# Moving two evictions of the input projection, and the convolution behind them, one step later

## What was changed

ScalarE takes both kinds of tiles of the input projection in the step after the one in which TensorE makes them. VectorE does the two further taps of the convolution, which read ScalarE's result and the same PSUM tile, two steps after instead of one, and frees the bank then. TensorE's order, the buffers and the order in which the banks are handed out stay as they were.

```diff
@@ ScalarE @@
-                if at_x(k) is not None:
-                    c, q = at_x(k)
+                if at_x(k - 1) is not None:
+                    c, q = at_x(k - 1)
                     ps, free = tile(("x", (c, q)))
                     if 16 * c + q >= 4:
                         s.wait_ge(ac_u, (16 * c + q - 4) // 2 + 1)
                     s.activation(cvt[:, q % 4 * CH:(q % 4 + 1) * CH], ps[:, 0:CH], AF.Identity,
                                  bias=cbias[:, q:q + 1], scale=cwt[:, q:q + 1]).then_inc(ac_tap, 1)
-                if at_r(k) is not None:
-                    c, q = at_r(k)
+                if at_r(k - 1) is not None:
+                    c, q = at_r(k - 1)
                     o = (16 * c + q) % RS * CH
                     ps, free = tile(("r", (c, q)))
@@ VectorE @@
-                if at_x(k - 1) is not None:
-                    c, q = at_x(k - 1)
+                if at_x(k - 2) is not None:
+                    c, q = at_x(k - 2)
                     n = c * 16 + q
                     ps, free = tile(("x", (c, q)))
                     sl = cvt[:, q % 4 * CH:(q % 4 + 1) * CH]
```

## The computation

```python
xn = layernorm(x)                                   # (4, 4096, 1024)
xc, res = split(xn @ W_in.T + b_in)                 # 2 x 2048 channels
u = silu(causal_conv(xc, conv_w, k=3) + conv_b)     # 3 taps in each channel
dlt, Bm, Cm = split(u @ W_x.T)                      # 64, 16, 16
delta = softplus(dlt @ W_dt.T + b_dt)
h[t] = exp(delta * A) * h[t-1] + delta * Bm * u     # 16 states a channel,
y[t] = (h[t] * Cm).sum(states)                      # reset every 256 tokens
mamba = (y * silu(res)) @ W_out.T + b_out
ffn = bitlinear(silu(bitlinear(xn, w_gate)) * bitlinear(xn, w_up), w_down)
out = x + mamba + ffn
```

## Where the time went without the edit

| quantity | before |
|---|---|
| time, median of 3 | 2620.49 us (2614.68 to 2673.71) |
| time of the profiled execution | 2617.98 us |
| its span, slowest core | 2616.4 us |
| busy: TensorE, ScalarE, VectorE, GpSimd | 70%, 71%, 66%, 55% |
| granted TensorE clock, this core | 0.857 |
| chain that ended last: TensorE, ScalarE, issue, VectorE, DMA | 27%, 25%, 16%, 11%, 10% |

### One profiled run, no edit

How to read it: one execution, slowest core, us unless ns; L and a number is a source line. 1 busy time by engine, 2 the same in 40 slices (tenths; PEclk the granted TensorE clock), 3 DMA queues, 4 the chain that set the end, 5 groups by cost and what they waited for, 6 DMA issues and landing times.

```text
span 2616.4 us, 46242 instructions; the slowest of 8 cores (2591.5 to 2616.4 us)
## 1 busy us (share of the span) xinstructions
PE 1834.1 (70%) x11276; PEld 1093.4 (42%) x11276; DVE 1737.8 (66%) x2091; ACT 1844.8 (71%) x3486; POOL 1436.6 (55%) x836
## 2 busy tenths in 40 slices
PE   1231554666545677587878887888798889799888
PEld 1221443343323344354545545554554554454434
DVE  3321677775556456787688767987797769879322
ACT  2256999987877768767686759776987879759211
POOL 0002455866687555764477436854675647867401
PEclk9565786688656898899979998999999999899999
DMA  5977664769566885465436472636544652483584
GB/s 132 277 240 247 188 187 137 224 199 270 149 177 206 247 259 177 132 212 176 152 102 190 149 218 63 210 114 204 169 127 134 206 192 97 135 259 112 163 280 149
DMA packets 331699, 474.93 MB, mean 182 GB/s; under 512 B 19699, under 2 KB 245235, under 8 KB 331381
## 3 DMA queue, kind: packets, MB, share of 16 engines
q1 hardware_dynamic: 331446, 471.97, 59.0%
HBM read 425.69 MB, written 46.20 MB: 180 GB/s over the span
## 4 chain that ended last, share of the span: by engine, by line
PE 27%; ACT 25%; issue 16%; DVE 11%; DMA 10%; POOL 6%; SPq 2%; ACTq 1%; DVEq 1%; POOLq 0%
ACT dAb L864 11%; PE psD L830 8%; DVE hbuf L1021 6%; PE psD L721 6%; PE psY L840 3%; PE psDB L701 3%; PE psD L762 3%; DMA gu<-w_inT 2%; POOL hC L1222 2%; ACT L893 2%; ACT guT L1003 2%; ACT L864 2%; DMA s_w<-guT 2%; PE psD L770 2%; DMA guT<-w_ffn 2%
## 5 line engine op out<-in xcount | busy, mean ns | idle before, releaser
L1222 POOL TENSOR_TENSOR hC<-hbuf,Cbc 128x1024 bf16<-128x1024 bf16 x512 | 1085.9, 2125 | 775.2 <-DVE hbuf L1021 572.4
L1021 DVE TENSOR_TENSOR_SCAN hbuf<-dAb,psDB 128x512 bf16<-128x512 bf16 x1024 | 1193.6, 1205 | 240.2 <-PE psDB L701 187.7
L864 ACT ACTIVATE dAb<-delta_t,alneg 128x255 bf16<-128x255 bf16 x2048 | 855.4, 494 | 2.7 <-ACT crow L943 0.6
L701 PE MATMUL psDB<-diagB,duT 128*128 128x256 bf16 x2048 | 429.2, 303 | 286.9 <-DVE hbuf L1021 245.8
L830 PE MATMUL psD<-wring,xqf 128*128 128x512 fp8e4 x2048 | 506.6, 395 | 72.9 <-DVE delta_t L1061 39.2
L840 PE MATMUL psY<-hC,eye 128*128 128x256 bf16 x2048 | 356.0, 303 | 33.2 <-DVE gated L1145 33.0
L701 PEld LDWEIGHTS psDB<-diagB,duT 128*128 128x128 bf16 x2048 | 198.0, 105 | 400.9 <-issue 355.8
L830 PEld LDWEIGHTS psD<-wring,xqf 128*128 128x128 bf16 x2048 | 198.9, 100 | 302.3 <-issue 121.4
L840 PEld LDWEIGHTS psY<-hC,eye 128*128 128x128 bf16 x2048 | 216.0, 108 | 137.6 <-issue 58.3
L721 PE MATMUL psD<-wring,guT 128*128 128x512 fp8e4 x1024 | 251.4, 393 | 17.0 <-DMA wring<-s_w 8.8
L762 PE MATMUL psD<-xnsc,wring 128*128 128x258 bf16 x1024 | 165.8, 314 | 123.1 <-DVEq L1078 65.5
(11 more groups left out here) (122 smaller groups left out, 1890.1 us busy)
## 6 DMA issues: line engine op xcount, KB each, us to landing
wring<-s_w SPq DMA_DIRECT2D x256, 512.0 KB, 6.4
guT<-w_ffn SPq DMA_DIRECT2D x192, 512.0 KB, 4.5
wring<-s_woutT SPq DMA_DIRECT2D x128, 512.0 KB, 7.0
wring<-s_winT SPq DMA_DIRECT2D x112, 512.0 KB, 6.5
gu<-w_inT SPq DMA_DIRECT2D x16, 1024.0 KB, 9.8
s_w<-guT SPq DMA_DIRECT2D x96, 128.0 KB, 4.7
xt<-xh SPq DMA_DIRECT2D x16, 512.0 KB, 6.8
s_winT<-wring SPq DMA_DIRECT2D x16, 512.0 KB, 11.2
```

Source lines behind the costliest of these rows:

```text
L701: mm = t.matmul(psDB[(2 * n + h) % 3][:].rearrange("p (n t) -> p n t", n=2)[:, :, tb * 128:(tb + 1) * 128], duT[Q // 2 % RT][:, (Q % 2 * 2 ...
L864: s.activation(dAb[n % RDA][:, i * CH + 1:(i + 1) * CH], delta_t[Q // 2 % RD][:, Q % 2 * CH + 1:(Q % 2 + 1) * CH], AF.Exp, bias=0.0, scale ...
L1021: v.tensor_tensor_scan(hbuf[k % RH][:, h * 512:(h + 1) * 512], dAb[k % RDA][:, h * 512:(h + 1) * 512], psDB[(2 * k + h) % 3][:], 0.0, ALU. ...
L1222: g_.tensor_tensor(hC[k % RHC][:], hbuf[k % RH][:], Cbc[u % RUN][:], ALU.mult).then_inc(po_mul, 1)
```

## A guess before measuring

The prediction took TensorE to have the most work where feed-forward tiles run beside the projection. Bank stalls of +55 us less about 15 us for vanished waits gave +40 us, so 2660 us, range 2605 to 2735 us.

## On the chip

The edit hardly moved the run time (-0.39%).

The kernel became slightly faster: 2606.77 us, median of 8 executions (2604.14 to 2612.53), against 2618.3 us before (median of 8 as well). The ratio is 0.9961, with a 95% interval of 0.9949 to 0.9973. In the profiled execution the slowest core's span went from 2616.4 to 2602.6 us, and the mean of the eight cores' spans fell by 11.7 us. Medians in this text are of all executions; ratios leave out those in which the cores of a die ran at a lower clock, so the ratios are what is compared.

What follows compares the result with a forecast made beforehand.

Steps and rivals of the forecast that it cites:

- ScalarE's wait for the product just made: At ScalarE's eviction of convolved tiles: 173.0 us idle for TensorE, much of which the change was to remove.
- VectorE's wait for ScalarE's tap: At VectorE's next tap: 148.6 us idle, nearly all for ScalarE's eviction, much of which the change was to remove.
- few of those waits set the end: ScalarE's and VectorE's waits: few set the end; ScalarE's decay factors run three steps ahead, TensorE has most work beside the projection.
- The bank stalls: TensorE's feed-forward tiles in steps with scans, waiting for PSUM banks held longer: 27 stalls at 2 us net, +55 us.
- the sum: Whole kernel: +55 us of bank stalls less about 15 us for vanished waits, giving +40 us.
- The term of 15 us: Waits that vanish with the change: about 15 us, taken off the +55 us of bank stalls.
- a way to the other side: ScalarE evicts gate tiles and makes delta earlier; a quarter of 173.0 us comes off, stalls hide in existing waits: about 2580 us.

## Looking back

### Why the prediction was wrong

The forecast was 2660 us, 40 us slower, from stalls of TensorE for PSUM banks that are held a step longer. Measured were 2606.77 us, ratio 0.9961 to the kernel before. That this lies just inside the forecast's range of 2605 to 2735 us is luck: the change went the other way.

The main cause of the gain is that ScalarE no longer stands for the product of a convolved tile ahead of the next step's decay factors and of the eviction of the feed-forward net's gate tiles (called gate tiles from here on; `gsb`). In steps 192 to 448 TensorE waited 28.1 us for gate tiles' banks before and not at all after (core 0). With ScalarE's wait for the projection's products put back at the end of its step in the changed kernel, TensorE waited 21.6 us for the gate tiles' banks again, and 22.7 us more than after the change for the banks of the convolved tiles, which that wait also delays; the kernel took 2665.46 us, ratio 1.0188 against 0.9961 for the change.

Two runs show that the standing itself is not the cost. With ScalarE's tap (its eviction of a convolved tile) right behind the decay factors, ScalarE stood 133.7 us for the product in this stretch, 134.8 us in the kernel before; TensorE waited 2.5 us for gate tiles and the ratio was 0.9928. With only the convolved tiles moved, and the other half of the projection evicted as before, ScalarE stood 99.3 us for that half's product, behind the gate tiles' eviction; TensorE waited 0.9 us for gate tiles (core 4), and the stretch was 28.9 us shorter than before (mean of cores 4 to 7). The gain needs VectorE's half as well: with ScalarE's evictions alone a step later the ratio was 1.0511.

How a single gate tile paid for it is read in the timeline of the kernel before (core 6):

```profile
1431.47 3.15 PE L830 MATMUL psD<-wring,xqf 128*128 128x512 fp8e4 x8 [4.13 <-DVE delta_t L1061]
...
1436.74 0.56 ACT L959 ACTIVATE cvt<-psD,cbias,cwt 128x256 f32<-128x256 f32 x1 [6.83 <-PE psD L762]
1437.20 1.69 ACT L864 ACTIVATE dAb<-delta_t,alneg 128x255 bf16<-128x255 bf16 x4
...
1438.91 1.28 ACT L907 ACT_TABLE_LOAD   x1
...
1440.20 1.27 ACT L907 ACTIVATE gsb<-psD,fst 128x512 bf16<-128x512 f32 x2
...
1441.25 1.89 PE L830 MATMUL psD<-wring,xqf 128*128 128x512 fp8e4 x8 [0.96 <-ACT gsb L907]
```

The gate tile, the first line, was complete at 1434.62 us (1431.47 + 3.15). ScalarE stood 6.83 us for the projection's product, then did its tap, the decay factors and a table load, and evicted the tile only from 1440.20 us; TensorE stood 0.96 us for its bank. After the change ScalarE is there early: it waits for gate tiles (77.5 us in steps 192 to 448, 10.0 before) and no longer they for it. The Trainium skill says in "PSUM — Partial Sum Buffer", section "Engine vs sequencer instructions", that ScalarE's, VectorE's and GpSimd's queues are strict FIFO; the trace agrees, as the finished tile lay 5.6 us behind ScalarE's earlier work.

Point by point:

- That the change removes much of ScalarE's wait for the product just made was right (165.6 to 32.9 us on core 0). That VectorE's wait for ScalarE's tap would go with it was not: it went from 148.6 to 117.5 us over the whole span, because it grew in steps 64 to 192, in which the feed-forward net's weights are also quantised (68.8 to 88.7 us on core 0), while it fell from 44.1 to 5.8 us in steps 192 to 448.
- The forecast held that few of those waits set the end, as ScalarE makes its decay factors three steps ahead. That was wrong. The gate tiles' eviction, on the same engine, is not ahead, and TensorE needs their banks.
- The bank stalls were forecast well, in mechanism and in size: a bank held a step longer, 27 stalls at 2 us, +55 us. From step 64 on TensorE waited for taps, which free those banks, 4 times before, 1.9 us in all, and 29 times after, 59.6 us (mean of the eight cores).
- The step that failed is the sum, "+55 us, less about 15 us for waits that now vanish". The term of 15 us, which the forecast gave without a working, was mis-sized: over the whole span TensorE's waits for taps grew by 59.4 us and its other waits fell by 70.3 us (mean of the eight cores). In steps 192 to 448 of core 0 the waits for delta fell by 21.6 us, for the scan by 16.5 and for gate tiles by 28.1, 66.2 us together. With VectorE's taps alone moved a step later, 30.6 us of new stalls there came with 37.2 us less for delta and the scan, and the stretch grew by 7.1 us. A stall of an engine that already stands 191.9 us in a stretch need not be added: part of it only replaces the next wait.
- The forecast named a way to the other side: ScalarE evicts gate tiles earlier, and the stalls hide in waits that are there already. That is what happened from step 192 on. Its 2580 us overstated the gain: the change lost 20.2 us in steps 64 to 192. With ScalarE's tap put ahead of the SiLU pair 13.6 us of that were left. 12.3 us of TensorE's waits in these steps are new stalls for taps, so the longer hold of the banks is a likely part of the rest, but no run settles it. VectorE's half of the change alone costs these steps 3.4 us, so most of the loss needs ScalarE's half too.

### What to carry to other kernels

When a change makes an engine that already waits stand somewhere new, do not add the new stalls: compare the engine's waits, all releasers together, over the same steps, and ask which of them the new stall replaces. In an in-order engine, judge a wait by the work queued behind it and who needs that, not by its length: 133.7 us of standing went with a ratio of 0.9928 when ScalarE's tap stood behind the step's decay factors, while putting the wait ahead of the next step's decay factors took the kernel from a ratio of 0.9961 to 1.0188. When a producer is moved a step later, try its consumer with it: here VectorE's half alone gave 1.0064, ScalarE's alone 1.0511, and both together 0.9961.

### What the runs showed of the hardware

In these traces a change of ScalarE's function tables cost the load alone: in the timeline of the kernel after (core 0) the load starts at 654.41 us, takes 1.28 us, and the SiLU behind it starts at 655.71 us. Over the 1408 loads of the eight cores each took 1.28 us, and the median time from a load's end to the next start on ScalarE was 0.012 us. The Trainium skill's "ScalarE: Activation LUTs", section "What ACT_TABLE_LOAD costs", gives 1283 ns for the load and about 1380 ns of drain beside it. The trace agrees with the load's figure (1.28 us) and shows nothing of the drain, as the SiLU starts 0.02 us behind the load and the decay factors before it (652.71 us, 1.69 us) end 0.01 us ahead of it; the measurement decides here.
